# Banded attention: row statistics aggregated on VectorE, power -1/2 on GpSimd, and the next rows normalised between the two

## The chip, the cores and the metric

The kernel runs on one core of a Trainium2 chip. The metric is the device time of one launch in microseconds (us). Rows of the profile name the engines PE (TensorE matmul), PEld (TensorE weight load), DVE (VectorE), ACT (ScalarE), POOL (GpSimd) and SP (SyncE).

## What is computed

The reference applies four residual layers to x, 2 batches of 2048 tokens of 256 numbers each. Each layer gets the layer-normalised x:

```
x = x + attention_a(layernorm(x))       # banded attention, span 64, its output layer-normalised with ln_w, ln_b
x = x + ffn(layernorm(x))               # mixture of 8 experts, 2 chosen for a token
x = x + attention_b(layernorm(x))       # linear attention, 16 heads
x = x + ffn(layernorm(x))

def _layernorm(x, axis=-1, eps=1e-05):
    return (x - mean(x)) / sqrt(var(x) + eps)

# attention_a
qkv = x @ W_qkv + b_qkv
scores = q @ k^T / sqrt(C * 64) * band_mask          # no softmax
out = scores @ v
return (out - mean(out)) * rsqrt(var(out) + 1e-5) * ln_w + ln_b
```

The change touches attention_a alone. It needs three sets of row statistics: of x (to normalise it for the projections), of the attention's output, and of x after the residual (to normalise it for the first mixture layer).

## The kernel before

The program has four stages, one behind the other, with a barrier between: `attention` (0 to 207 us), `mixture(1)`, `linear_attention` (from about 520 us), `mixture(2)`. The 4096 tokens are 32 tiles of 128 rows, worked on in G = 8 groups of GT = 4 tiles. Everything below is in `attention`.

Each engine has its own program, written out by hand, and the engines meet at semaphores. All of them loop over g with a software pipeline, so in iteration g:

- **TensorE** (line 619 on) projects group g to q, k and v (`project`), transposes the rows of group g+1 (`turn`), computes scores and values of group g-1, transposes the normalised residual rows of group g-3 (`turn_1`) and their expert logits (`logits`).
- **ScalarE** (line 352 on) takes q and k from PSUM (line 376), normalises the residual rows of group g-3 (`normalise_1`, line 397, with a scale and the `shift` that VectorE computes), copies the transposed rows of group g+1 as their high part (`copy_rows`, line 367), rounds expert weights (line 381), and takes the attention's output (line 388).
- **VectorE** (line 436 on) has most of the small steps, in this order: `front(g+1)` normalises x of the next group (line 471); `measure_x(g+2)`, `keep_logits(g-4)` and `measure_out(g-2)` (bn_stats, lines 447 and 453); `moments_of` turns these statistics, and those of the residual from the iteration before, into means and reciprocal roots; `shift_of_residual` (line 476); `out_rows(g-2)` normalises the output (line 484), in iteration 9 `last_rows` instead (lines 492 and 496); `take_v(g)` (line 505); `masked(g-1, 0 and 1)` multiplies scores by the mask (lines 520 to 526); `left(g+1)` computes the low part of the transposed rows (line 512); `masked(g-1, 2 and 3)`; `measure_residual(g-2)` (line 459).
- **GpSimd** (line 582 on) adds a bias to x (`add_bias(g)`, line 590), subtracts rounded from staged expert weights (`left_of_weights(g-1)`, line 606, two instructions of 128x1024), and computes the residual of group g-2 (lines 595 and 600).
- **SyncE** moves x in and x and the normalised rows out, and stages the expert weights.

`moments` (line 162) is a helper on VectorE: 18 instructions on tiles of 128 x 4 to 12 that combine the even and odd halves that bn_stats leaves, then take an integer first guess of the reciprocal root and refine it three times, each instruction waiting for the one before it. `moments_of(lo, hi)` (line 461) calls it once an iteration. The statistics tile `a_st` has 12 columns of six numbers: 0 to 3 for x, 4 to 7 for the output, 8 to 11 for the residual. Since x's columns are used again by each group, `front(g+1)` has to read their means before the next moments are computed; it therefore stands at the head of the iteration.

```
461                 def moments_of(lo, hi):
463                     steps.wait()
464                     moments(dve, steps, hi - lo, of=st, at=lo)
```

The linear attention stage does the same task another way: `bn_aggr` gives mean and variance (line 1351), VectorE adds epsilon (line 1353), and GpSimd raises the sum to the power -1/2 (line 1322).

Of the kernel before, what the change touches and what calls it, by code (L numbers as in the profile page):

```python
# [18 lines left out]
ALU = mybir.AluOpType  # L19
# [3 lines left out]
P = 128  # L23
# [91 lines left out]
def _program(nc, ctx, x, w_qkv, bqkv_cols, b_qkv, ln_w, ln_b, wq_t, bq_cols, wk_t, b_k, wv_t, b_v, wo_t, b_o,  # L115
# [128 lines left out]
    def attention(logit):  # L244
        G = GROUPS
        with ExitStack() as c:
# [22 lines left out]
            st = sb("a_st", [P, 3 * GT, 6], c=c)  # L269
            shift = sb("a_shift", [P, GT], c=c)  # L270

# [8 lines left out]
            s_dve = sem("a_dve_steps")  # L280
            s_rows = sem("a_rows")
# [71 lines left out]
            def _(act):  # L353
# [36 lines left out]
                def normalise_1(g):  # L390

                    act.wait_ge(s_sh, g + 1)
                    if g >= 2:
                        act.wait_ge(s_rout[g % 2], 16 * (g // 2))
                        act.wait_ge(s_tt, g - 1)
                    for t in range(GT):
                        act.activation(rows1[:, g % 2, t, :], x_sb[:, g * GT + t, :], ACT.Identity,
                                       scale=rs[:, 2 * GT + t:2 * GT + t + 1], bias=shift[:, t:t + 1]).then_inc(s_rows1, 1)
# [37 lines left out]
            def _(dve):  # L436
# [6 lines left out]
                def measure_x(g):  # L443

                    dve.wait_ge(s_x[g], 16)
                    for t in range(GT):
                        steps.did(dve.bn_stats(st[:, t, :], x_sb[:, g * GT + t, :]))
# [13 lines left out]
                def moments_of(lo, hi):  # L461

                    steps.wait()
                    moments(dve, steps, hi - lo, of=st, at=lo)

                def front(g):

                    if g >= 2:
                        dve.wait_ge(s_xt, g - 1)
                    for t in range(GT):  # L470
                        dve.tensor_scalar(rows[:, g % 2, t, :], x_sb[:, g * GT + t, :], mean[:, t:t + 1], rs[:, t:t + 1],
                                          ALU.subtract, ALU.mult).then_inc(s_rows, 1)

                def shift_of_residual():

                    dve.scalar_tensor_tensor(shift[:, :], mean[:, 2 * GT:3 * GT], -1.0, rs[:, 2 * GT:3 * GT],
                                             ALU.mult, ALU.mult).then_inc(s_sh, 1)

                def out_rows(g):
# [3 lines left out]
                    for t in range(GT):  # L483
                        dve.tensor_scalar(n_sb[:, t, :], o_sb[:, g % 2, t, :], mean[:, GT + t:GT + t + 1], rs[:, GT + t:GT + t + 1],
                                          ALU.subtract, ALU.mult).then_inc(s_n, 1)

                def last_rows(g):
# [3 lines left out]
                    for t in range(GT):  # L491
                        dve.scalar_tensor_tensor(n_sb[:, t, :], o_sb[:, g % 2, t, :], mean[:, GT + t:GT + t + 1], lw[:, :],
                                                 ALU.subtract, ALU.mult).then_inc(s_n, 1)
                    for t in range(GT):
                        dve.wait_ge(s_n, GT * g + t + 1)
                        dve.scalar_tensor_tensor(x_sb[:, g * GT + t, :], n_sb[:, t, :], rs[:, GT + t:GT + t + 1], x_sb[:, g * GT + t, :],
# [40 lines left out]
                moments_of(0, GT)  # L537
# [7 lines left out]
                moments_of(0, GT)  # L545
                dve.wait_ge(s_cst, 16)
                dve.wait_ge(s_b, 16 * 6)
                for g in range(G + 3):
                    if g + 1 < G:
                        front(g + 1)  # L550
# [6 lines left out]
                    lo = 0 if g + 2 < G else GT if g < G + 2 else 2 * GT  # L557
                    hi = 3 * GT if g >= 3 else 2 * GT if g >= 2 else GT
                    if g >= 4:
                        dve.wait_ge(s_rows1, GT * (g - 3))  # L560
                    moments_of(lo, hi)
                    if g >= 3:
                        shift_of_residual()
                    if 2 <= g < G + 1:
                        out_rows(g - 2)
                    elif g == G + 1:
                        last_rows(g - 2)
                    if g < G:
                        take_v(g)
# [13 lines left out]
            def _(pool):  # L583
                pool.wait_ge(s_b, 16 * 6)
# [24 lines left out]
                for g in range(G + 1):  # L609
# [4 lines left out]
                    if g >= 2:  # L614
# [1069 lines left out]
```

## Time and profile before

| | us |
|---|---|
| median of 3 runs | 1018.15 |
| lowest and highest | 1016.22, 1021.11 |
| the profiled execution's own time | 1019.87 |
| its span in the profile | 1018.0 |
| TensorE busy (share of the span) | 855.6 (84%) |
| VectorE busy | 599.1 (59%) |
| GpSimd busy | 514.7 (51%) |
| ScalarE busy | 441.2 (43%) |
| mean granted TensorE clock | 0.911 of 2.4 GHz |

The span runs from the first to the last instruction of one profiled execution. Busy shares are averages over four stages with different limits, so the stage that is changed has to be looked at by itself. The profile's page cuts the span into 40 slices of 25.45 us; the attention stage is the first eight of them. "Idle before" in a row is the time for which an engine stood idle ahead of an instruction, and the arrow names what ended it. L numbers are lines of the kernel.

### The profile page before, as it was taken

Reading aid. Unit: us, or ns where it says so; the run is one execution under the profiler, and the core shown is the slowest. Engines: PE = TensorE matmul, PEld = TensorE weight load, DVE = VectorE, ACT = ScalarE, POOL = GpSimd, SP = SyncE. Lnnn points to the kernel's source line nnn. Section 1 sums busy time; section 2 is a strip of 40 time slices with the busy share of each in tenths; the row PEclk is TensorE's granted clock in tenths of the full one; section 3 lists DMA queues with packets and bytes.
Section 4 is the critical chain, followed back from the end, with each engine's and each line's share of the span. In section 5 each row is a group of like instructions: output and inputs, shape, how many; then the busy total and the mean of one; then the engine's idle time right before and its main releaser. Section 6 shows DMA issues by size and latency. Waiting matters only on the chain. (4 is left out here: it accounts for less than half of the span.)

```text
span 1018.0 us, 20029 instructions
## 1 busy us (share of the span) xinstructions
PE 855.6 (84%) x5560; PEld 765.5 (75%) x5560; DVE 599.1 (59%) x1569; ACT 441.2 (43%) x881; POOL 514.7 (51%) x352
## 2 busy tenths in 40 slices
PE   4899997433999999999538998998349999999994
PEld 4788997322999999989427777997239999989993
DVE  7886764482555556556335675774916556556552
ACT  2435553231555555555213332344325555555552
POOL 1457655003677787877411321110037777777873
PEclk9899998556999999999859999998559999999997
DMA  9544453185344444444342000333944444444443
GB/s 305 213 166 154 157 180 131 63 284 219 60 75 75 79 80 75 74 77 78 44 141 81 0 1 1 104 124 105 332 170 70 75 75 76 80 80 77 79 70 36
DMA packets 80769, 111.08 MB, mean 109 GB/s; under 512 B 15200, under 2 KB 67040, under 8 KB 80160
## 3 DMA queue, kind: packets, MB, share of 16 engines
q0 software_dynamic: 27264, 37.82, 22.9%
q1 hardware_dynamic: 50752, 70.19, 20.0%
q10 hardware_dynamic: 2656, 1.85, 0.7%
q8 instruction: 52, 0.85, 0.4%
q14 instruction: 45, 0.37, 0.1%
HBM read 62.62 MB, written 47.22 MB: 108 GB/s over the span
## 5 line engine op out<-in xcount | busy, mean ns | idle before, releaser
L985 POOL DMA_INDIRECT m_xg<-row_table,m_idx x142 | 160.4, 1130 | 167.1 <-issue 85.1
L1090 DVE TENSOR_TENSOR m_ht_lo<-m_ht,m_ht_hi 128x512 fp32r<-128x512 f32 x142 | 98.5, 694 | 147.9 <-ACT m_ht L1042 147.9
L1041 ACT ACTIVATE m_ht_hi<-bank 128x512 fp32r<-128x512 f32 x142 | 85.0, 599 | 207.6 <-PE bank L1138 207.5
L992 POOL DMA_INDIRECT sum<-m_y_sc,m_idx x71 | 115.2, 1623 | 43.2 <-SPq L1014 22.2
L992 POOL DMA_INDIRECT out_x<-m_y_sc,m_idx x71 | 113.8, 1603 | 42.2 <-SPq L1014 23.2
L234 PE MATMUL bank<-w_hi,m_xt_hi 128*128 x284 | 102.7, 443 | 1.1 <-ACT m_xt_hi L1028 1.1
L234 PE MATMUL bank<-w_hi,m_ht_hi 128*128 x568 | 102.0, 301 | 1.5 <-ACT m_ht_hi L1041 1.5
L1076 DVE TENSOR_TENSOR m_h<-bank,m_b 128x512 f32<-128x512 f32 x142 | 97.2, 684 | 5.6 <-PE bank L239 5.5
L1084 DVE TENSOR_TENSOR m_y<-bank,m_b 128x256 f32<-128x256 f32 x142 | 60.3, 425 | 58.2 <-PE bank L239 57.7
L239 PE MATMUL bank<-w_hi,m_ht_lo 128*128 x568 | 90.6, 281 | 0.0
L239 PE MATMUL bank<-w_hi,m_xt_lo 128*128 x284 | 90.2, 399 | 0.0
L236 PE MATMUL bank<-m_w_lo,m_ht_hi 128*128 x568 | 89.9, 280 | 0.0
L236 PE MATMUL bank<-m_w_lo,m_xt_hi 128*128 x284 | 89.7, 397 | 0.0
L1138 PE MATMUL bank<-cst,m_h 128*128 128x128 f32 x568 | 85.9, 274 | 1.0 <-DVE m_h L1076 0.9
L1042 ACT ACTIVATE m_ht<-bank 128x512 f32<-128x512 f32 x142 | 84.1, 593 | 0.0
L1028 ACT ACTIVATE m_xt_hi<-bank 128x256 fp32r<-128x256 f32 x142 | 54.7, 385 | 60.4 <-PE bank L1104 42.4
L1104 PE MATMUL bank<-cst,m_xg 128*128 128x128 f32 x284 | 55.2, 276 | 28.8 <-DMA m_xg<-row_table,m_idx 28.8
L234 PEld LDWEIGHTS bank<-w_hi,m_ht_hi 128*128 128x128 f32 x568 | 76.6, 190 | 2.1 <-issue 1.9
L239 PEld LDWEIGHTS bank<-w_hi,m_ht_lo 128*128 128x128 f32 x568 | 76.8, 188 | 0.4 <-DVE m_ht_lo L1090 0.2
L236 PEld LDWEIGHTS bank<-m_w_lo,m_ht_hi 128*128 128x128 f32 x568 | 76.9, 188 | 0.0
L1104 PEld LDWEIGHTS bank<-cst,m_xg 128*128 128x128 f32 x284 | 40.1, 142 | 48.8 <-DMA m_xg<-row_table,m_idx 29.2
L1063 DVE TENSOR_TENSOR m_xt_lo<-bank,m_xt_hi 128x256 fp32r<-128x256 f32 x142 | 59.0, 416 | 28.0 <-ACT m_xt_hi L1028 27.9
(200 smaller groups left out, 1694.6 us busy)
## 6 DMA issues: line engine op xcount, KB each, us to landing
m_w_lo<-w_low SPq DMA_DIRECT2D x8, 2048.0 KB, 13.1
a_stage<-in_w SPq DMA_DIRECT2D x16, 512.0 KB, 4.2
w_low<-a_stage SPq DMA_DIRECT2D x16, 512.0 KB, 2.9
a_x_sb<-in_x SPq DMA_DIRECT2D x8, 512.0 KB, 9.5
sum<-a_x_sb SPq DMA_DIRECT2D x8, 512.0 KB, 2.9
row_table<-a_rows_sb SPq DMA_DIRECT2D x8, 512.0 KB, 3.3
m_b<-in_b SPq DMA_DIRECT2D x2, 2048.0 KB, 15.9
b_x_sb<-sum SPq DMA_DIRECT2D x8, 512.0 KB, 3.7
```

What stands on the lines that cost most here:

```text
L234: pe.matmul(to, hi(k), w_hi(k), start=(k == 0), stop=False)
L236: pe.matmul(to, hi(k), w_lo(k), start=False, stop=False)
L239: mm = pe.matmul(to, lo(k), w_hi(k), start=False, stop=(k == chunks - 1))
L985: pool.indirect_dma_start(xg[s % RING][:, :], None, table, bass.IndirectOffsetOnAxis(idx[:, s:s + 1], 0)).then_inc(s_g[s % RING], 16)
L992: pool.indirect_dma_start(total, bass.IndirectOffsetOnAxis(idx[:, s:s + 1], 0), y_sc[s % RING][:, :], None, compute_op=ALU.add).then_inc(s ...
L1041: act.activation(ht_hi[:, :, :], in_bank, ACT.Gelu).then_inc(f_ghi, 1)
L1042: act.activation(ht[:, :, :], in_bank, ACT.Gelu).then_inc(f_gelu, 1)
L1076: dve.tensor_tensor(h_sb[:, :], bank[1][:, :], b1_sb[:, ds(now, 1), :].rearrange("p a n -> p (a n)"), ALU.add).then_inc(f_hb, 1)
L1084: dve.tensor_tensor(y_sb[:, :], bank[3][:, 0:D], b2_sb[:, ds(before, 1), :].rearrange("p a n -> p (a n)"), ALU.add).then_inc(f_yb, 1)
L1090: dve.tensor_tensor(ht_lo[:, :, :], ht[:, :, :], ht_hi[:, :, :].bitcast(F32), ALU.subtract).then_inc(f_glo, 1)
L1104: mm = pe.transpose(bank[0][:, k * P:(k + 1) * P], xg[r][:, k * P:(k + 1) * P], ident)
L1138: mm = pe.transpose(bank[2][:, k * P:(k + 1) * P], h_sb[:, k * P:(k + 1) * P], ident)
```

## The change

`moments` is no longer called in this stage. `variances(lo, hi)` takes its place: one `bn_aggr` for each column and one addition of epsilon, after which VectorE raises a semaphore. GpSimd has a new step `roots(n, lo, hi)`, a single power -1/2 on the same 4 to 12 columns. It stands behind `left_of_weights` and ahead of `residual` in GpSimd's loop, which now has G + 3 = 11 iterations instead of 9; the first two roots stand ahead of the loop and of its wait for the biases. The statistics tile gets four more columns, so that x of odd groups (12 to 15) and of even groups (0 to 3) no longer share any; `span(g)` gives the columns of an iteration.

On VectorE `front(g+1)` moves from the head of the iteration to behind `variances`; then VectorE waits for this iteration's root, and the output rows follow. `shift_of_residual` moves from ahead of the output rows (or last rows) to behind them. The number of DMAs and their order are the same.

```diff
--- before.py
+++ after.py
@@ -266,8 +266,21 @@
             o_sb = sb("o_sb", [P, 2, GT, D], c=c)
             n_sb = sb("n_sb", [P, GT, D], c=c)
             zeros = sb("zeros", [P, ROW], c=c)
-            st = sb("a_st", [P, 3 * GT, 6], c=c)
+            st = sb("a_st", [P, 4 * GT, 6], c=c)
             shift = sb("a_shift", [P, GT], c=c)
+            mean_var = sb("a_mean_var", [P, 4 * GT, 2], c=c)
+            var_eps = sb("a_var_eps", [P, 4 * GT], c=c)
+            rsq = sb("a_rsqrt", [P, 4 * GT], c=c)
+            minus_half = sb("a_minus_half", [P, 4 * GT], c=c)
+
+            def of_x(g):
+
+                return 3 * GT * (g % 2)
+
+            def span(g):
+
+                return (0 if g + 2 < G and g % 2 == 0 else 2 * GT if g == G + 2 else 3 * GT if g == 1 else GT,
+                        GT if g == 0 else 2 * GT if g == 2 else 4 * GT if g + 2 < G and g % 2 else 3 * GT)
 
             s_x = [sem(f"a_x{g}") for g in range(G)]
             s_id, s_cst, s_w, s_b = sem("a_identity"), sem("a_constants"), sem("a_weights"), sem("a_small_weights")
@@ -278,6 +291,7 @@
             s_zero = sem("a_zeroed")
             s_z = sem("a_zeros_out")
             s_dve = sem("a_dve_steps")
+            s_power, s_var, s_rsq = sem("a_exponent"), sem("a_variances"), sem("a_rsqrts_ready")
             s_rows = sem("a_rows")
             s_whi, s_wlo = sem("a_w_hi_ready"), sem("a_w_lo_ready")
             s_xt, s_xhi, s_xlo = sem("a_xt_psum"), sem("a_xn_hi_ready"), sem("a_xn_lo_ready")
@@ -395,7 +409,7 @@
                         act.wait_ge(s_tt, g - 1)
                     for t in range(GT):
                         act.activation(rows1[:, g % 2, t, :], x_sb[:, g * GT + t, :], ACT.Identity,
-                                       scale=rs[:, 2 * GT + t:2 * GT + t + 1], bias=shift[:, t:t + 1]).then_inc(s_rows1, 1)
+                                       scale=rsq[:, 2 * GT + t:2 * GT + t + 1], bias=shift[:, t:t + 1]).then_inc(s_rows1, 1)
 
                 def take_turned(g):
 
@@ -444,7 +458,7 @@
 
                     dve.wait_ge(s_x[g], 16)
                     for t in range(GT):
-                        steps.did(dve.bn_stats(st[:, t, :], x_sb[:, g * GT + t, :]))
+                        steps.did(dve.bn_stats(st[:, of_x(g) + t, :], x_sb[:, g * GT + t, :]))
 
                 def measure_out(g):
 
@@ -458,22 +472,25 @@
                         dve.wait_ge(s_res, GT * g + t + 1)
                         steps.did(dve.bn_stats(st[:, 2 * GT + t, :], x_sb[:, g * GT + t, :]))
 
-                def moments_of(lo, hi):
+                def variances(lo, hi):
 
                     steps.wait()
-                    moments(dve, steps, hi - lo, of=st, at=lo)
+                    for i in range(lo, hi):
+                        steps.did(dve.bn_aggr(mean_var[:, i, :], st[:, i, :]))
+                    steps.wait()
+                    dve.tensor_scalar(var_eps[:, lo:hi], mean_var[:, lo:hi, 1], LN_EPS, None, ALU.add).then_inc(s_var, 1)
 
                 def front(g):
 
                     if g >= 2:
                         dve.wait_ge(s_xt, g - 1)
                     for t in range(GT):
-                        dve.tensor_scalar(rows[:, g % 2, t, :], x_sb[:, g * GT + t, :], mean[:, t:t + 1], rs[:, t:t + 1],
+                        dve.tensor_scalar(rows[:, g % 2, t, :], x_sb[:, g * GT + t, :], mean_var[:, of_x(g) + t, 0:1], rsq[:, of_x(g) + t:of_x(g) + t + 1],
                                           ALU.subtract, ALU.mult).then_inc(s_rows, 1)
 
                 def shift_of_residual():
 
-                    dve.scalar_tensor_tensor(shift[:, :], mean[:, 2 * GT:3 * GT], -1.0, rs[:, 2 * GT:3 * GT],
+                    dve.scalar_tensor_tensor(shift[:, :], mean_var[:, 2 * GT:3 * GT, 0], -1.0, rsq[:, 2 * GT:3 * GT],
                                              ALU.mult, ALU.mult).then_inc(s_sh, 1)
 
                 def out_rows(g):
@@ -481,7 +498,7 @@
                     if g >= 1:
                         dve.wait_ge(s_res, GT * g)
                     for t in range(GT):
-                        dve.tensor_scalar(n_sb[:, t, :], o_sb[:, g % 2, t, :], mean[:, GT + t:GT + t + 1], rs[:, GT + t:GT + t + 1],
+                        dve.tensor_scalar(n_sb[:, t, :], o_sb[:, g % 2, t, :], mean_var[:, GT + t, 0:1], rsq[:, GT + t:GT + t + 1],
                                           ALU.subtract, ALU.mult).then_inc(s_n, 1)
 
                 def last_rows(g):
@@ -489,11 +506,11 @@
                     dve.wait_ge(s_res, GT * g)
                     dve.wait_ge(s_xb, g + 1)
                     for t in range(GT):
-                        dve.scalar_tensor_tensor(n_sb[:, t, :], o_sb[:, g % 2, t, :], mean[:, GT + t:GT + t + 1], lw[:, :],
+                        dve.scalar_tensor_tensor(n_sb[:, t, :], o_sb[:, g % 2, t, :], mean_var[:, GT + t, 0:1], lw[:, :],
                                                  ALU.subtract, ALU.mult).then_inc(s_n, 1)
                     for t in range(GT):
                         dve.wait_ge(s_n, GT * g + t + 1)
-                        dve.scalar_tensor_tensor(x_sb[:, g * GT + t, :], n_sb[:, t, :], rs[:, GT + t:GT + t + 1], x_sb[:, g * GT + t, :],
+                        dve.scalar_tensor_tensor(x_sb[:, g * GT + t, :], n_sb[:, t, :], rsq[:, GT + t:GT + t + 1], x_sb[:, g * GT + t, :],
                                                  ALU.mult, ALU.add).then_inc(s_res, 1)
 
                 def take_v(g):
@@ -534,7 +551,8 @@
                                       bg_sb[:, :].unsqueeze(1).to_broadcast([P, GT, EXPERTS]), ALU.add).then_inc(s_lgs, 1)
 
                 measure_x(0)
-                moments_of(0, GT)
+                variances(0, GT)
+                dve.wait_ge(s_rsq, 1)
                 front(0)
                 dve.wait_ge(s_whi, 1)
                 dve.tensor_tensor(w_lo[:, :, 0:2 * D], w_sb[:, :, 0:2 * D], w_hi[:, :, 0:2 * D].bitcast(F32), ALU.subtract).then_inc(s_wlo, 1)
@@ -542,29 +560,30 @@
                 dve.wait_ge(s_whi, 2)
                 dve.tensor_tensor(w_lo[:, :, 2 * D:3 * D], w_sb[:, :, 2 * D:3 * D], w_hi[:, :, 2 * D:3 * D].bitcast(F32), ALU.subtract).then_inc(s_wlo, 1)
                 measure_x(1)
-                moments_of(0, GT)
+                variances(3 * GT, 4 * GT)
                 dve.wait_ge(s_cst, 16)
                 dve.wait_ge(s_b, 16 * 6)
                 for g in range(G + 3):
-                    if g + 1 < G:
-                        front(g + 1)
                     if g + 2 < G:
                         measure_x(g + 2)
                     if g >= 4:
                         keep_logits(g - 4)
                     if 2 <= g < G + 2:
                         measure_out(g - 2)
-                    lo = 0 if g + 2 < G else GT if g < G + 2 else 2 * GT
-                    hi = 3 * GT if g >= 3 else 2 * GT if g >= 2 else GT
                     if g >= 4:
                         dve.wait_ge(s_rows1, GT * (g - 3))
-                    moments_of(lo, hi)
-                    if g >= 3:
-                        shift_of_residual()
+                    variances(*span(g))
+                    if g + 1 < G:
+                        dve.wait_ge(s_rsq, g + 2)
+                        front(g + 1)
+                    if g >= 2:
+                        dve.wait_ge(s_rsq, g + 3)
                     if 2 <= g < G + 1:
                         out_rows(g - 2)
                     elif g == G + 1:
                         last_rows(g - 2)
+                    if g >= 3:
+                        shift_of_residual()
                     if g < G:
                         take_v(g)
                     if 1 <= g <= G:
@@ -581,7 +600,13 @@
 
             @block.gpsimd
             def _(pool):
-                pool.wait_ge(s_b, 16 * 6)
+                pool.memset(minus_half[:, :], -0.5).then_inc(s_power, 1)
+                pool.wait_ge(s_power, 1)
+
+                def roots(n, lo, hi):
+
+                    pool.wait_ge(s_var, n + 1)
+                    pool.tensor_tensor(rsq[:, lo:hi], var_eps[:, lo:hi], minus_half[:, lo:hi], ALU.pow).then_inc(s_rsq, 1)
 
                 def add_bias(g):
 
@@ -606,12 +631,16 @@
                         pool.tensor_tensor(stage[:, q, :].bitcast(F32R), stage[:, q, :], of_expert(hi, e).bitcast(F32),
                                            ALU.subtract).then_inc(s_left, 1)
 
-                for g in range(G + 1):
+                roots(0, 0, GT)
+                roots(1, 3 * GT, 4 * GT)
+                pool.wait_ge(s_b, 16 * 6)
+                for g in range(G + 3):
                     if g < G:
                         add_bias(g)
                     if 1 <= g <= EXPERTS:
                         left_of_weights(g - 1)
-                    if g >= 2:
+                    roots(g + 2, *span(g))
+                    if 2 <= g <= G:
                         residual(g - 2)
 
             @block.tensor
```

## Rows read from the trace of the kernel before

**Rows 1.** TensorE in order of time, instructions behind idle time: start us, us, engine, line
```profile
15.01 1.19 PE L234 MATMUL bank<-a_xn_hi,a_w_hi 128*128 128x512 f32 x2 [2.10 <-DVE a_xn_lo L512]
29.30 1.19 PE L234 MATMUL bank<-a_xn_hi,a_w_hi 128*128 128x512 f32 x2 [3.47 <-DVE a_xn_lo L512]
78.37 0.70 PE L677 MATMUL bank<-v_sb,sc 128*128 128x256 f32 x2 [2.75 <-DVE sc L526]
169.89 1.22 PE L677 MATMUL bank<-v_sb,sc 128*128 128x256 f32 x2 [5.17 <-DVE sc L526]
187.49 1.97 PE L217 MATMUL bank<-cst,a_rows_sb 128*128 128x128 f32 x8 [7.10 <-ACT a_rows_sb L397]
```
**Rows 2.** ScalarE in order of time: the second q chunk of iterations 3, 4, 5
```profile
67.47 0.69 ACT L376 ACTIVATE q_t<-bank,bqk 128x512 f32<-128x512 f32 x1 [0.61 <-PE bank L239]
...
90.98 0.69 ACT L376 ACTIVATE q_t<-bank,bqk 128x512 f32<-128x512 f32 x1 [0.61 <-PE bank L239]
...
109.91 0.69 ACT L376 ACTIVATE q_t<-bank,bqk 128x512 f32<-128x512 f32 x1 [0.62 <-PE bank L239]
```
**Rows 3.** VectorE in order of time: first moments instruction, and front behind the last
```profile
6.38 0.17 DVE L175 TENSOR_TENSOR ra<-a_st 128x4 f32<-128x4 f32 x1
...
9.44 1.38 DVE L471 TENSOR_SCALAR a_rows_sb<-a_x_sb,mean,rs 128x256 f32<-128x256 f32 x4
```
**Rows 4.** VectorE and GpSimd in order of time, start of the linear attention stage
```profile
521.34 0.38 DVE L1351 BATCH_NORM_AGGREGATE b_mean_var<-st 128x2 f32<-128x6 f32 x4
521.76 0.17 DVE L1353 TENSOR_SCALAR b_var_eps<-b_mean_var 128x4 f32<-128x4 f32 x1
522.08 1.05 POOL L1322 TENSOR_TENSOR b_rsqrt<-b_var_eps,b_minus_half 128x4 f32<-128x4 f32 x1 [7.01 <-DVE b_var_eps L1353]
523.17 1.39 DVE L1361 TENSOR_SCALAR b_rows_sb<-b_x_sb,b_mean_var,b_rsqrt 128x256 f32<-128x256 f32 x4 [1.24 <-POOL b_rsqrt L1322]
```
**Rows 5.** Groups by line on GpSimd: busy us, mean ns of one
```profile
L1316 POOL MEMSET b_minus_half<- 128x4 f32 x1 | 0.1, 105 | 0.0
```
**Rows 6.** Busy time by stretch (PE first, PEclk granted clock), and two gaps of TensorE
```profile
29.30:35.00 5.70, 5.70 (x14) 4.45 (x15) 5.67 (x9) 0.89 (x2) 4.83 (x3) 0.50 1.07 399
...
542.12:548.00 5.88, 5.88 (x19) 4.66 (x20) 3.95 (x15) 1.02 (x2) 2.58 (x2) 0.71 0.56 169
...
542.12 0.73 PE L234 MATMUL bank<-b_w_hi,b_xn_hi 128*128 128x512 f32 x2 [2.40 <-ACT b_xn_hi L1252]
555.58 0.72 PE L234 MATMUL bank<-b_w_hi,b_xn_hi 128*128 128x512 f32 x2 [0.70 <-ACT b_xn_hi L1252]
```
**Rows 7.** GpSimd and VectorE in order of time, iteration 3
```profile
63.88 4.80 POOL L606 TENSOR_TENSOR a_stage<-a_stage,w_hi 128x1024 fp32r<-128x1024 f32 x2
...
64.59 4.87 DVE L471 TENSOR_SCALAR a_rows_sb<-a_x_sb,mean,rs 128x256 f32<-128x256 f32 x4
...
76.71 1.28 DVE L505 TENSOR_TENSOR v_sb<-bank,bv_sb 128x512 f32<-128x512 f32 x2
77.91 0.28 DVE L523 TENSOR_TENSOR sc<-bank,cst 128x128 f32<-128x128 f32 x1
```
**Rows 8.** GpSimd and TensorE in order of time, iteration 5
```profile
106.82 2.40 POOL L606 TENSOR_TENSOR a_stage<-a_stage,w_hi 128x1024 fp32r<-128x1024 f32 x1 [2.02 <-ACT w_hi L381]
...
115.30 1.03 PE L217 MATMUL bank<-cst,a_rows_sb 128*128 128x128 f32 x8
```
**Rows 9.** VectorE in order of time, iteration 8: first moments instruction, output rows
```profile
164.53 0.55 DVE L175 TENSOR_TENSOR ra<-a_st 128x8 f32<-128x8 f32 x1
...
168.13 1.38 DVE L484 TENSOR_SCALAR n_sb<-o_sb,mean,rs 128x256 f32<-128x256 f32 x4
```
**Rows 10.** VectorE in order of time, iteration 9: last rows, and what follows them
```profile
185.26 1.67 DVE L492 SCALAR_TENSOR_TENSOR n_sb<-o_sb,mean,lw 128x256 f32<-128x256 f32 x4
...
188.43 1.40 DVE L459 BATCH_NORM_STATS2 a_st<-a_x_sb 128x6 f32<-128x256 f32 x4
```
**Rows 11.** GpSimd in order of time, its first instruction on data
```profile
12.06 2.35 POOL L590 TENSOR_TENSOR a_x_sb<-a_x_sb,lb 128x1024 f32<-128x1024 f32 x1 [11.63 <-DMA bg_sb<-in_bg]
```

## The prediction

> **What bounds the kernel now.** I read the page's 40 slices first: the attention stage fills the first eight, and TensorE is busy nearly all the time in the middle of them. So a cheaper VectorE program can pay only where TensorE stands idle or runs slowly because of VectorE. The chain that ended last doesn't help, because it reaches back only to the second mixture stage. I therefore listed TensorE's gaps in order of time [rows 1]: five gaps before 190 us, of 2.10, 3.47, 2.75, 5.17 and 7.10 us. Four of them end with a VectorE result, the fifth with ScalarE's rows, which wait for VectorE's shift. The last view is the pace of the loop, read from ScalarE's second take of a q chunk in iterations 3, 4 and 5 [rows 2]: 23.51 us from the first to the second, 18.93 us from the second to the third, with the same TensorE work in both. So one stall costs 23.51 - 18.93 = 4.6 us with the slow clock behind it, and iterations 4 to 7 run at TensorE's pace.
>
> **What is removed.** 13 calls of the moments helper, 18 small VectorE instructions each. From the first of them to the first row of front is 9.44 - 6.38 = 3.06 us, for 4 columns [rows 3]; a call on 12 columns is hardly longer.
>
> **What is added.** The linear attention stage of this kernel already does the new thing on 4 columns [rows 4]: four aggregations 0.38 us (so about 0.075 us for each further one), the addition of epsilon 0.17 us, then GpSimd's power 0.15 us after that ends, 1.05 us long, and VectorE continues 0.04 us behind it. Together with the 0.04 us between statistics and sums, a 4-column call takes 0.42 + 0.04 + 0.17 + 0.15 + 1.05 + 0.04 = 1.87 us, so it saves 1.2 us where VectorE waits for it. In the loop the power has up to 8 or 12 columns. No row shows that. The lower end is 1.05 us for any width, the upper end for 12 columns is three times that, 3.15 us. A GpSimd memset of 4 columns takes 0.105 us [rows 5], so almost all of the 1.05 us is arithmetic, and I take 0.10 + 0.235 us a column: 2.0 us for 8, 2.9 us for 12. The semaphore waits that are added on VectorE have behind them, in order, front, the rows of the output, the shift, take_v and the masks, and TensorE waits for the last three of these through v and the scores. On GpSimd the root is queued behind both weight subtractions, and the residual behind the root.
>
> **Start.** Project(0) begins at 15.01 us, at the end of the chain moments, front, transposes, copy, rest. All of it moves up by 1.2 us: the weights (copied 9.90 to 10.96 us) are there in time. Gain 1.2 us.
>
> **First gap of the loop.** TensorE waits 3.47 us before 29.30 us [rows 1] for the rest of the second row group, which VectorE reaches late, after a second call of moments that was also held up by a GpSimd addition. In the new order that call is over some 4 us earlier, and VectorE waits for ScalarE's copy only. Then the gap is the one that the same chain has at 15.01 us with VectorE free, 2.10 us. Gain 1.4 us. The clock: behind the gap of 3.47 us the granted clock is 0.50 for 5.70 us, 1.2 GHz throughout, 0.50 x 5.70 = 2.8 us lost. Behind a gap of 2.40 us in the linear attention stage it is 0.71 on the mean of 5.88 us, 1.7 us lost [rows 6]. I take the difference, 1.1 us of gain, with 0 and 2.8 us as ends.
>
> **Iteration 3, the stall at 78.37 us.** The first four rows of front take 4.87 us instead of 1.38 us, because two weight subtractions run on GpSimd from 63.88 to 68.68 us; then follow statistics, moments, output rows (1.38 us in every iteration [rows 9]), take_v and the mask, and TensorE starts 0.46 us after the mask does [rows 7]. New: statistics come first (bn_stats isn't held up by GpSimd), so all 8 of them and the 12 aggregations lie under the weight work. At 68.7 us epsilon is added, at about 68.9 us both the power and front are ready to run. If these two exclude one another, front ends at 68.9 + 2.9 + 1.4 = 73.2 us, the output rows end 1.3 us and the shift 0.1 us later, and the mask starts after 1.2 us of take_v at 75.8 us; TensorE starts at 76.3 us, and not at 78.37 us. It was free at 75.62 us, so 0.7 us of gap is left. A gap of 0.70 us left the clock alone [rows 6]. Gain 4.6 - 0.7 = 3.9 us; 4.6 us with a short power or no exclusion, 3.6 us with 3.15 us.
>
> Whether a power holds front up is not shown by a row; weight subtractions do [rows 7], and I take it for the same. The Trainium skill has a rule on it ("SBUF — State Buffer", Who interferes with whom): a VectorE instruction in a two-port mode and a GpSimd instruction exclude each other for the whole instruction, whichever came first, and it counts tensor_scalar from SBUF to SBUF among those that can. By it iteration 3 gives 3.9 us, without it 4.6 us.
>
> **Iterations 4 to 7.** In iteration 5 the second weight subtraction ends at 109.22 us, and moments start behind it [rows 8]. New: epsilon by 109.7 us, front and power done by 109.7 + 1.4 + 2.9 = 114.0 us. TensorE turns these rows at 115.30 us [rows 8], so 1.3 us are in hand. ScalarE's normalising, now behind front and the output rows, ends at about 117.9 us and delays its copy by 1.5 us; the turn that needs this comes at about 120.6 us. VectorE stands idle several times in each iteration on top of that. Cost nothing; without this cover the cost would be the lateness itself in each of four iterations.
>
> **Iteration 8.** Moments begin at 164.53 us, output rows at 168.13 us [rows 9]. New: 8 aggregations from 164.47 us, 0.68 us, epsilon 0.2 us, 0.15 + 2.0 + 0.05 us: 167.55 us. Gain 0.6 us (0.3 to 1.5).
>
> **Iterations 9 and 10, a loss.** The shift stood ahead of the last rows; now it is behind them, and these take 188.43 - 185.26 = 3.2 us [rows 10]. ScalarE, TensorE's turn at 187.49 us, and logits hang on that shift, with nothing beside them. Before, 3.2 us of moments; now 0.04 + 0.68 + 0.2 + 0.15 + 2.0 + 0.05 = 3.1 us: nothing gained there. With 3.2 us of last rows in between, less the 0.1 us, that is -3.1 us (-2.2 us with a flat power). The last call, 4 columns, gives back 1.2 us. Sum -1.9 us.
>
> **Sum.** 1.2 + 1.4 + 1.1 + 3.9 + 0.6 - 1.9 = 6.3 us. The profiled run took 1019.87 us with a span of 1018.0 us; the median of three is 1018.15 us, so 6.3 us (0.6%) off it gives 1011.9 us. All in favour: power flat, clock kept: 1.2 + 1.4 + 2.8 + 4.6 + 1.5 - 1.0 = 10.5 us, 1007.7 us. All against: 1.2 + 1.4 + 0 + 3.6 + 0.3 - 2.1 = 4.4 us, 1013.8 us.
>
> **Rivals.**
> *The stall of iteration 3 only gets shorter.* That front took 4.87 us [rows 7] means that its rows wait one by one. If root and front alternate badly, or normalising and the copy behind the late shift hold TensorE's next turn, 2 us of gap stay and with them 1.7 us of slow clock: iteration 3 gives 0.9 us and the sum 3.3 us, 1014.9 us. For it: three engines wait on one result there. Against: some 2 us of statistics and aggregations go under the weight work.
> *The first root starts late.* GpSimd's first instruction on data begins at 12.06 us, for it waited for a bias [rows 11]; what it could have done before then isn't shown. If it could not run before, root(0) ends at 13.1 us instead of 8.2 us and project(0) starts 3.7 us later than now. Sum -3.7 + 1.4 + 1.1 + 3.9 + 0.6 - 1.9 = 1.4 us, 1016.8 us. Against: the first power of the later stage took 1.05 us like the others [rows 4]. The Trainium skill ("GPSIMD Engine Reference", Instruction dispatch) puts about 6 us of code loading on the first call of a freshly loaded function; from the configuration at 0.8 us that would be over before the root is due, and from the first call it would be this rival.
> *Slower: the wide power becomes the bound.* If it takes over 4.2 us for 12 columns, front(g+1) is later than TensorE's turn in iterations 3 to 6. At 6 us: TensorE waits 3.8 us in iteration 3, and its clock falls, -1; iterations 4 to 6 stall 1.8 us each with up to 1.7 us of slow clock, -10; iteration 8 -1.4; the end -4 with the wide power ahead of the shift. Sum about -13 us, 1031 us. The sign turns at about 4.4 us. Against: it needs more than three times the 4-column time.
>
> **Chances.** Forecast 0.62; shorter stall 0.20; late root 0.07; slower 0.07; the rest 0.04. About 0.5%, 5.1 us, which is a time of 1013.1 us, is what a measurement of this kernel can tell from no change. Faster by more: 0.56 from the forecast, 0.05 from the shorter stall: 0.61. Within: 0.06 + 0.14 + 0.07 + 0.03: 0.30. Slower: 0.09. The range from 1007.5 to 1016.5 us leaves out the slow end, most of the late root, and little else.
>
> **What would show it.** A power of 12 columns at 2.9 us; project(0) at 13.8 us, project(1) at 26.7 us with a short stretch of slow clock; no gap over 1 us from there to iteration 8; the last gap but one longer by 3 us with last rows between root and shift. It is wrong if wide powers are over 4 us, if first GpSimd work starts after 8 us, or if gaps show up before transposes in iterations 4 to 7.

## The result

The changed kernel takes 1010.93 us (median of 5, 1007.34 to 1011.16) where the kernel before takes 1018.04 us in the same comparison (median of 5); the ratio is 0.9923, with a 95% interval from 0.9898 to 0.9949. The change makes the kernel 0.8% faster, 7.1 us between the medians. 1011.9 us was forecast.

The profiled execution took 1010.61 us with a span of 1008.8 us, 9.2 us less than before. The attention stage can be compared more closely, since the same last instruction ends it in both profiles (the eighth addition of the logits' bias): it starts at 206.49 us before and at 198.09 us after, 8.4 us earlier. The first view is the order of time on TensorE, instructions behind idle time, and answers to [rows 1]:

```profile
13.77 1.19 PE L234 MATMUL bank<-a_xn_hi,a_w_hi 128*128 128x512 f32 x2 [2.10 <-DVE a_xn_lo L529]
27.09 0.70 PE L234 MATMUL bank<-a_xn_hi,a_w_hi 128*128 128x512 f32 x2 [2.10 <-DVE a_xn_lo L529]
161.11 1.22 PE L706 MATMUL bank<-v_sb,sc 128*128 128x256 f32 x2 [4.26 <-DVE sc L543]
180.44 1.97 PE L217 MATMUL bank<-cst,a_rows_sb 128*128 128x128 f32 x8 [9.74 <-ACT a_rows_sb L411]
```

The stall of iteration 3 is gone without a rest: there is no gap between 27.09 and 161.11 us. The gap ahead of the last turn but one has grown from 7.10 to 9.74 us. The pace of the loop says the same. These are ScalarE's takes of the second q chunk in iterations 3, 4 and 5, as in [rows 2]:

```profile
64.20 0.69 ACT L390 ACTIVATE q_t<-bank,bqk 128x512 f32<-128x512 f32 x1 [0.61 <-PE bank L239]
...
83.12 0.69 ACT L390 ACTIVATE q_t<-bank,bqk 128x512 f32<-128x512 f32 x1 [0.62 <-PE bank L239]
...
102.04 0.69 ACT L390 ACTIVATE q_t<-bank,bqk 128x512 f32<-128x512 f32 x1 [0.62 <-PE bank L239]
```

Iteration 3 takes 83.12 - 64.20 = 18.92 us, as long as iteration 4; it was 23.51 us.

Next, VectorE and GpSimd in iteration 3 of the changed kernel, in order of time; it answers to [rows 7]:

```profile
62.86 2.40 POOL L631 TENSOR_TENSOR a_stage<-a_stage,w_hi 128x1024 fp32r<-128x1024 f32 x1 [0.96 <-ACT w_hi L395]
...
64.06 0.91 DVE L479 BATCH_NORM_AGGREGATE a_mean_var<-a_st 128x2 f32<-128x6 f32 x12
65.00 0.29 DVE L481 TENSOR_SCALAR a_var_eps<-a_mean_var 128x12 f32<-128x12 f32 x1
65.20 1.37 DVE L488 TENSOR_SCALAR a_rows_sb<-a_x_sb,a_mean_var,a_rsqrt 128x256 f32<-128x256 f32 x4
...
65.37 2.37 POOL L609 TENSOR_TENSOR a_rsqrt<-a_var_eps,a_minus_half 128x12 f32<-128x12 f32 x1
...
67.77 1.38 DVE L501 TENSOR_SCALAR n_sb<-o_sb,a_mean_var,a_rsqrt 128x256 f32<-128x256 f32 x4 [1.20 <-POOL a_rsqrt L609]
69.07 0.15 DVE L493 SCALAR_TENSOR_TENSOR a_shift<-a_mean_var,a_rsqrt 128x4 f32<-128x4 f32 x1
```

The twelve aggregations run under the weight subtraction (62.86 to 65.26 us), and the addition of epsilon is held until it ends: 0.29 us instead of 0.17 us. Then front and the power run side by side: four rows in 1.37 us, their normal length, inside a power of 2.37 us. VectorE still waits 1.20 us for the root, and the output rows follow.

The end of the stage, VectorE in order of time, answers to [rows 10]:

```profile
170.74 0.19 DVE L549 TENSOR_TENSOR logit<-bank,bg_sb 128x32 f32<-128x32 f32 x1 [1.73 <-PE bank L729]
...
174.95 1.67 DVE L509 SCALAR_TENSOR_TENSOR n_sb<-o_sb,a_mean_var,lw 128x256 f32<-128x256 f32 x4 [1.76 <-POOL a_rsqrt L609]
176.54 1.66 DVE L513 SCALAR_TENSOR_TENSOR a_x_sb<-n_sb,a_rsqrt,a_x_sb 128x256 f32<-128x256 f32 x4
178.12 0.15 DVE L493 SCALAR_TENSOR_TENSOR a_shift<-a_mean_var,a_rsqrt 128x4 f32<-128x4 f32 x1
...
187.20 0.19 DVE L549 TENSOR_TENSOR logit<-bank,bg_sb 128x32 f32<-128x32 f32 x1 [7.61 <-PE bank L729]
```

The shift that ScalarE and TensorE wait for stands 178.12 - 174.95 = 3.2 us behind the root, with the last rows in between. This is the loss that the forecast named.

By these times the gain adds up like this: start 1.24 us (15.01 to 13.77 us), first gap and its clock 2.0 us (the take of q in iteration 2 comes 3.27 us earlier in all), iteration 3 4.6 us, iteration 8 1.8 us (the logits' bias of group 5 moves from 180.43 to 170.74 us, 9.69 us in all, of which 7.86 us were there in iteration 4), the end -1.3 us. Sum 8.4 us.

### The profile page after: what moved, and what is told of

It reads as the page before. It is cut to its first block and busy times, and to the rows that moved or that the text cites. A ratio compares the mean times of both kernels' runs of the same rounds, so it can differ in the third digit from the quotient of the medians.

```text
span 1008.8 us, 19929 instructions
## 1 busy us (share of the span) xinstructions
PE 853.1 (85%) x5560; PEld 764.5 (76%) x5560; DVE 570.2 (57%) x1444; ACT 441.4 (44%) x881; POOL 535.1 (53%) x366
```

## The experiments

Each one is an edit of the changed kernel. For "attention ends" I read the start of the same last instruction in each profile: 206.49 us for the kernel before, 198.09 us for the changed one. The rest of the program, which no edit touches, took between 805.7 and 813.3 us in the profiled executions (span less that start), and the end of the stage leaves that scatter out. It has some of its own. Four of these kernels (the changed one, and those of the first and the last two experiments) run the same code up to iteration 2, and ScalarE's second take of q there comes at 47.96, 48.66, 47.42 and 47.57 us. So two profiles of the same code can be 1.2 us apart, and for a difference of 1 us I compare the steps of the loop.

**Shift ahead of the last rows.**

```diff
                     if g >= 2:
                         dve.wait_ge(s_rsq, g + 3)
+                    if g >= 3:
+                        shift_of_residual()
                     if 2 <= g < G + 1:
                         out_rows(g - 2)
                     elif g == G + 1:
                         last_rows(g - 2)
-                    if g >= 3:
-                        shift_of_residual()
```

> The shift of the residual is computed right behind the wait for the root, ahead of output rows and last rows, as in the kernel before. My theory: in iteration 9 of the changed kernel the last rows (3.2 us) stand between root and shift with nothing beside them, so the run comes out 3.2 us under the changed kernel, some 1007.7 us, 10 us under the kernel before, and ScalarE's last but one normalising starts at about 175.1 us instead of 178.3 us. Rival (the tail hides the shift behind other work): no difference from the changed kernel, 1010.9 us.

Measured: 1007.27 us, ratio 0.9895 (0.9875 to 0.9915); attention ends at 195.77 us. VectorE in order of time:

```profile
171.58 0.19 DVE L549 TENSOR_TENSOR logit<-bank,bg_sb 128x32 f32<-128x32 f32 x1 [1.73 <-PE bank L729]
...
175.80 0.16 DVE L493 SCALAR_TENSOR_TENSOR a_shift<-a_mean_var,a_rsqrt 128x4 f32<-128x4 f32 x1 [1.76 <-POOL a_rsqrt L609]
175.89 1.67 DVE L509 SCALAR_TENSOR_TENSOR n_sb<-o_sb,a_mean_var,lw 128x256 f32<-128x256 f32 x4
...
184.89 0.19 DVE L549 TENSOR_TENSOR logit<-bank,bg_sb 128x32 f32<-128x32 f32 x1 [4.42 <-PE bank L729]
```

From one logits' bias to the next it is 13.31 us instead of 16.46 us: 3.15 us, the length of the last rows. (This execution came 0.84 us later into that stretch; so the stage's end shows 2.3 us.) The rival, that the tail hides the shift, is out. Moving the shift back gives back what the new order cost.

**Front back at the head of the iteration.**

```diff
                 for g in range(G + 3):
+                    if g + 1 < G:
+                        dve.wait_ge(s_rsq, g + 2)
+                        front(g + 1)
                     if g + 2 < G:
                         measure_x(g + 2)
...
                     variances(*span(g))
-                    if g + 1 < G:
-                        dve.wait_ge(s_rsq, g + 2)
-                        front(g + 1)
```

> Front goes back to the head of the iteration, statistics and power stay as changed. My theory: most of the gain of iteration 3 is the cheaper statistics, the order gives only what front hides under the power. In iteration 3 the mask comes about 1.0 us later than in the changed kernel (72.5 us instead of 71.5 us), the gap is under 1 us, the clock stays, and the run is 1 us over the changed kernel: 1012 us. Rival (the order removed the stall): the stall and slow clock of iteration 3 come back, 3 to 4.6 us, 1014 to 1015.5 us.

Measured: 1012.63 us, ratio 0.9937 (0.9917 to 0.9958), by which it can't be told from the changed kernel; but attention ends at 201.82 us, 3.7 us later. Of these, 0.4 us are there in iteration 2 already, within the scatter; 3.2 us come in two steps of 1.6 us, in iterations 4 and 5. In time, 1012.63 us lies with the theory (1012 us) and not with the rival (1014 us or more); in the stage the size is the rival's, and the place is neither's: both had named iteration 3. The two new gaps of TensorE:

```profile
93.11 0.70 PE L706 MATMUL bank<-v_sb,sc 128*128 128x256 f32 x2 [1.40 <-DVE sc L543]
113.60 0.70 PE L706 MATMUL bank<-v_sb,sc 128*128 128x256 f32 x2 [1.35 <-DVE sc L543]
```

There is none in iteration 3. VectorE and GpSimd in order of time show why it stalls an iteration later:

```profile
59.84 2.39 POOL L631 TENSOR_TENSOR a_stage<-a_stage,w_hi 128x1024 fp32r<-128x1024 f32 x1
61.76 1.59 DVE L488 TENSOR_SCALAR a_rows_sb<-a_x_sb,a_mean_var,a_rsqrt 128x256 f32<-128x256 f32 x4
63.29 2.40 POOL L631 TENSOR_TENSOR a_stage<-a_stage,w_hi 128x1024 fp32r<-128x1024 f32 x1 [1.06 <-ACT w_hi L395]
...
78.14 4.75 POOL L631 TENSOR_TENSOR a_stage<-a_stage,w_hi 128x1024 fp32r<-128x1024 f32 x2
78.88 4.81 DVE L488 TENSOR_SCALAR a_rows_sb<-a_x_sb,a_mean_var,a_rsqrt 128x256 f32<-128x256 f32 x4
...
87.76 2.28 POOL L609 TENSOR_TENSOR a_rsqrt<-a_var_eps,a_minus_half 128x12 f32<-128x12 f32 x1 [4.87 <-DVE a_var_eps L481]
```

In iteration 3 front falls for the most part between two weight subtractions and takes 1.59 us; in iteration 4 the two subtractions come back to back and it takes 4.81 us. So the new place of front is worth more than the 1.4 us of cover under the power. From iteration 2 on, front no longer meets the weight subtractions (1.37 or 1.38 us for four rows in each iteration); in iteration 1 it still does, 3.52 us from 29.45 us on, where the kernel has no stall.

**Root on VectorE, order as changed.**

```diff
-                    dve.tensor_scalar(var_eps[:, lo:hi], mean_var[:, lo:hi, 1], LN_EPS, None, ALU.add).then_inc(s_var, 1)
+                    v, r, a, b, h = (t[:, lo:hi] for t in (var_eps, rsq, ra, rb, half))
+                    steps.chain(dve.tensor_scalar(v, mean_var[:, lo:hi, 1], LN_EPS, None, ALU.add))
...
+                    last.then_inc(s_rsq, 1)
...
-                    roots(g + 2, *span(g))
```

> Same order and same aggregation, but the root is computed on VectorE with the integer guess and three refinements of the kernel before (11 small instructions, about 2.2 us), nothing on GpSimd. My theory: iteration 3 loses about 0.2 us only, since 1.0 us of slack stands before its first mask; the start loses 1.0 us, iterations 8 and 9 0.4 us each, the last call 1.0 us: 3 us over the changed kernel, 1014 us. Rival (the gain comes from GpSimd doing the root): all 7 us are gone, 1018 us. Other rival (GpSimd's power is no faster than VectorE): 1011 us.

Measured: 1014.68 us, ratio 0.9964 (0.9946 to 0.9982); attention ends at 202.57 us, 4.5 us later than in the changed kernel. TensorE's gaps in order of time:

```profile
14.62 0.77 PE L234 MATMUL bank<-a_xn_hi,a_w_hi 128*128 128x512 f32 x1 [2.10 <-DVE a_xn_lo L539]
27.91 0.70 PE L234 MATMUL bank<-a_xn_hi,a_w_hi 128*128 128x512 f32 x2 [2.10 <-DVE a_xn_lo L539]
162.68 1.22 PE L713 MATMUL bank<-v_sb,sc 128*128 128x256 f32 x2 [4.75 <-DVE sc L553]
```

The start loses 0.85 us, iteration 3 has no gap, and the gap of iteration 8 grows by 0.5 us. So the stall of iteration 3 goes without GpSimd's power too; the power pays at the places where VectorE has nothing else to do. The forecast was 3 us, in four places, and these come to 2.9 us: 0.85 us at the start, 0.5 us in iteration 8, 0.5 us in iteration 9 (a gap of 10.25 us instead of 9.74 us) and 1.1 us at the last call (5.25 us instead of 4.16 us). Another 1.3 us are clock: behind the gap of iteration 8 the granted clock is 0.51 on the mean of 5.92 us, and 0.73 in the changed kernel. The profile of the run "The last group's statistics" below has 0.50 there behind the changed kernel's own gap of 4.26 us, so these 1.3 us can't be put down to the root.

**Both undone.**

The edits of the two runs before, together. Aggregation and the separate columns are left of the change, and one thing more, which the expectation overlooks: the shift still stands behind the output rows and last rows.

> Both undone: root on VectorE as in e3 and front at the head of the iteration as in e2; only bn_aggr and the separate columns of x are left of the change. If the two parts add: attention ends at 198.1 + 3.7 + 4.5 = 206.3 us in its profile, the time of the kernel before, 1018 us. If one part alone removes most of the stall of iteration 3 (they overlap): the stall comes back whole only here, 4.6 us on top of the single losses, or the end is later than in the kernel before. If aggregation is worth something by itself: 1 us or more under the kernel before.

Measured: 1019.91 us, ratio 1.0016 (1.0004 to 1.0027); attention ends at 206.84 us, 0.35 us later than in the kernel before (206.49 us). The stall of iteration 3 is back, in TensorE's order of time:

```profile
75.91 0.70 PE L713 MATMUL bank<-v_sb,sc 128*128 128x256 f32 x2 [2.25 <-DVE sc L553]
```

The near tie at the end is the sum of a gain and a loss. VectorE in order of time, logits of groups 5 and 6, first in this run and then in the kernel before:

```profile
177.89 0.19 DVE L559 TENSOR_TENSOR logit<-bank,bg_sb 128x32 f32<-128x32 f32 x1 [1.73 <-PE bank L736]
...
182.60 1.67 DVE L519 SCALAR_TENSOR_TENSOR n_sb<-o_sb,a_mean_var,lw 128x256 f32<-128x256 f32 x4
...
185.77 0.16 DVE L503 SCALAR_TENSOR_TENSOR a_shift<-a_mean_var,a_rsqrt 128x4 f32<-128x4 f32 x1
...
194.85 0.19 DVE L559 TENSOR_TENSOR logit<-bank,bg_sb 128x32 f32<-128x32 f32 x1 [7.61 <-PE bank L736]
```

```profile
180.43 0.19 DVE L532 TENSOR_TENSOR logit<-bank,bg_sb 128x32 f32<-128x32 f32 x1 [1.73 <-PE bank L700]
...
194.25 0.19 DVE L532 TENSOR_TENSOR logit<-bank,bg_sb 128x32 f32<-128x32 f32 x1 [4.42 <-PE bank L700]
```

Up to the logits of group 5 this run is 2.5 us ahead of the kernel before. Then 16.96 us pass instead of 13.82 us: 3.1 us are lost, the length of the last rows (182.60 to 185.77 us) that stand ahead of the shift, as in the first experiment. The last call is 0.25 us shorter. So aggregation with the separate columns is worth some 2.8 us by itself, and the late shift takes them back. No run has aggregation with the shift in its old place; the 2.8 us are read from the parts of this one.

The four ends are 198.1 us (both), 201.8 us (power only), 202.6 us (order only), 206.8 us (neither). The parts together give 8.7 us, and one by one 3.7 + 4.5 = 8.2 us. Scatter and clock are in these numbers: 0.4 us in the 3.7 us, 1.3 us in the 4.5 us, and the same 1.3 us in the 8.7 us, since the granted clock behind the gap of iteration 8 is 0.52 with both undone. So the 8.4 us of the whole change are 8.7 us of power and order, 2.8 us of aggregation, and -3.1 us of late shift. Power and order nearly add, though not place by place: each alone removes the gap of iteration 3, and the one without the order brings new gaps in iterations 4 and 5.

**The power twice.**

```diff
+                    pool.tensor_tensor(rsq_too[:, lo:hi], var_eps[:, lo:hi], minus_half[:, lo:hi], ALU.pow)
                     pool.tensor_tensor(rsq[:, lo:hi], var_eps[:, lo:hi], minus_half[:, lo:hi], ALU.pow).then_inc(s_rsq, 1)
```

> Each root is computed twice on GpSimd, first into a spare tile, so a root of 12 columns takes 4.7 us instead of 2.3 us, one of 4 columns 2.0 us. The rival of the prediction (front waits for the power, so TensorE's turn is late from 4.2 us on): gaps of TensorE ahead of its transposes in iterations 3 to 6, 0.5 us or more each with part of the slow clock. Theory after the first traces (a power doesn't hold front up): no gap ahead of the transposes; VectorE's wait for the root grows by 2.3 us, the first mask of iteration 3 is 1.4 us late and those of iterations 4 and 5 0.2 us, so a gap ahead of values in iteration 3; start 1.0, iterations 8 and 9 1.6 each, last call 1.0 us. Attention ends 7 to 9 us later than in the changed kernel, the run takes 1018 to 1020 us.

Measured: 1017.1 us, ratio 0.9990 (0.9977 to 1.0003); attention ends at 204.78 us, 6.7 us later than in the changed kernel. TensorE in order of time:

```profile
74.49 0.70 PE L708 MATMUL bank<-v_sb,sc 128*128 128x256 f32 x2 [1.27 <-DVE sc L544]
165.05 1.22 PE L708 MATMUL bank<-v_sb,sc 128*128 128x256 f32 x2 [5.87 <-DVE sc L544]
```

GpSimd in order of time, iteration 3:

```profile
66.81 2.37 POOL L610 TENSOR_TENSOR a_rsqrt_too<-a_var_eps,a_minus_half 128x12 f32<-128x12 f32 x1
69.16 2.27 POOL L611 TENSOR_TENSOR a_rsqrt<-a_var_eps,a_minus_half 128x12 f32<-128x12 f32 x1
```

The root of 12 columns now takes 71.43 - 66.81 = 4.6 us, over the 4.2 us that the slower rival named as its point, and yet no transposes wait in iterations 3 to 6. A late root delays the output rows, v and the masks, not front. Twice the power costs 6.7 of the 8.4 us that the stage had gained, a little less than the 7 to 9 us that were expected. (Two powers in a row are not one long instruction; that a power doesn't hold front up is shown by the next run.)

**Power at work before front.**

```diff
                     if g + 1 < G:
+                        steps.did(dve.bn_stats(spare_st[:, :], cst[:, 0:D]))
                         dve.wait_ge(s_rsq, g + 2)
                         front(g + 1)
```

> One more bn_stats (0.33 us) on VectorE between the addition of epsilon and front, so that the power is at work before front's first row. If a running power holds front up for its whole length: front's first row in iterations 4 and 5 takes some 2.3 us and the output rows start 1.4 us or more behind the end of the power. If not: four rows of 0.40 us each in 1.4 us, output rows within 0.1 us of the end of the power, and no more than 0.3 us lost anywhere.

One execution, 1011.01 us; attention ends at 198.76 us. VectorE and GpSimd in iteration 4, in order of time:

```profile
83.44 0.42 DVE L578 BATCH_NORM_STATS2 a_spare_st<-cst 128x6 f32<-128x256 f32 x1
83.61 2.28 POOL L611 TENSOR_TENSOR a_rsqrt<-a_var_eps,a_minus_half 128x12 f32<-128x12 f32 x1 [0.63 <-DVE a_var_eps L482]
83.77 1.36 DVE L489 TENSOR_SCALAR a_rows_sb<-a_x_sb,a_mean_var,a_rsqrt 128x256 f32<-128x256 f32 x4
85.92 1.39 DVE L502 TENSOR_SCALAR n_sb<-o_sb,a_mean_var,a_rsqrt 128x256 f32<-128x256 f32 x4 [0.78 <-POOL a_rsqrt L611]
```

The power started 0.16 us ahead of front, and front's four rows take 1.36 us, all within it. A running power doesn't hold front up.

**The last group's statistics ahead of the logits.** The edit of the first experiment, and:

```diff
-                    if g >= 4:
+                    if 4 <= g < G + 2:
                         keep_logits(g - 4)
...
                         shift_of_residual()
+                    if g == G + 2:
+                        keep_logits(g - 4)
```

> As e1, and in iteration 10 the statistics, root and shift of the last group come before VectorE waits for the logits of the group before. My theory: the last normalising then runs beside TensorE's logits of group 6, at about 181.6 us instead of 189.2 us; the stage ends 4 us earlier than in e1, 7.3 us under the changed kernel: 1003.6 us. Rival (TensorE's transposes and logits at the slow clock fill that time anyway): as e1, 1007.7 us.

Measured: 1000.67 us, ratio 0.9839 (0.9815 to 0.9863); attention ends at 191.46 us, 4.3 us before the first experiment and 6.6 us before the changed kernel. VectorE in order of time:

```profile
180.59 0.38 DVE L479 BATCH_NORM_AGGREGATE a_mean_var<-a_st 128x2 f32<-128x6 f32 x4
182.29 0.16 DVE L493 SCALAR_TENSOR_TENSOR a_shift<-a_mean_var,a_rsqrt 128x4 f32<-128x4 f32 x1 [1.12 <-POOL a_rsqrt L611]
184.91 0.19 DVE L549 TENSOR_TENSOR logit<-bank,bg_sb 128x32 f32<-128x32 f32 x1 [2.45 <-PE bank L731]
191.46 0.19 DVE L549 TENSOR_TENSOR logit<-bank,bg_sb 128x32 f32<-128x32 f32 x1 [6.36 <-PE bank L731]
```

The last shift is ready before the logits of the group before, so ScalarE's last normalising runs under TensorE's logits. The distance of the last two lines is 6.55 us where it was 10.89 us. The 4 us that were expected of the stage are there; the run as a whole is 6.6 us under the first experiment, and what the other 2.3 us are stays open: the intervals of the two ratios are 2 us or more to either side.

**Masks first in iteration 8.** The last edit, and:

```diff
                         measure_out(g - 2)
+                    if g == G:
+                        masked(g - 1, 0)
+                        masked(g - 1, 1)
...
-                    if 1 <= g <= G:
+                    if 1 <= g < G:
                         masked(g - 1, 0)
                         masked(g - 1, 1)
```

> As e4, and in iteration 8, where nothing is projected, the first two masks come ahead of the aggregation, so that TensorE doesn't wait for the output rows. My theory: the gap of 4.26 us ahead of values is gone, a gap of some 2.7 us ahead of the turn of normalised rows takes its place, and part of the slow clock goes: 3 to 4.4 us under e4, 996.5 to 997.7 us. Rival (the chain root, shift, normalising, turn ends last in iteration 8 anyway): as e4, 1000.7 us.

Measured: 997.02 us, ratio 0.9799 (0.9784 to 0.9814); attention ends at 187.38 us. TensorE in order of time:

```profile
161.78 1.09 PE L217 MATMUL bank<-cst,a_rows_sb 128*128 128x128 f32 x8 [2.34 <-ACT a_rows_sb L411]
174.07 1.97 PE L217 MATMUL bank<-cst,a_rows_sb 128*128 128x128 f32 x8 [6.90 <-ACT a_rows_sb L411]
```

The gap of 4.26 us ahead of values is replaced by one of 2.34 us ahead of the turn, 4.1 us come off, and this version is the fastest: 2.0% under the kernel before. Part of the 4.1 us is clock: behind its gap the run before had a granted clock of 0.50 on the mean of 5.92 us, this one has full clock behind 161.78 us. With the 0.71 that three other profiles show behind the gap of 4.26 us, the stage would have gained some 1.2 us less.

## Why the prediction held, point by point

- **Start.** Forecast 1.2 us, measured 1.24 us. Root and front came as forecast, 7.12 and 8.21 us. The rival of a late first root is out: GpSimd's first power began 0.15 us after epsilon and took 1.05 us. The code loading that the Trainium skill describes ("GPSIMD Engine Reference", Instruction dispatch) is not to be seen at this call.
- **First gap.** Forecast 1.4 us and 1.1 us of clock, measured 2.0 us together. The gap is 2.10 us as forecast, and the granted clock behind it 0.71 on the mean of 5.91 us, as behind the 2.40 us gap of [rows 6]. What is missing are 0.4 us in project(0): four pairs of its matmuls take 1.05 to 1.19 us instead of some 0.62 us, where it was three before; the granted clock of this stretch is given as 1.00, so the cause stays open. These sizes vary from profile to profile of the same code (the 47.42 to 48.66 us above). The gap is 2.10 us with both parts undone too, so it doesn't need the new order, as the forecast had it: aggregation and the separate columns are enough.
- **Iteration 3.** Forecast 3.9 us, measured 4.6 us. **The step that failed** is that a power holds front up. It made the forecast 0.7 us too small. The Trainium skill's rule ("SBUF — State Buffer", Who interferes with whom) is that of a VectorE instruction in a two-port mode and a GpSimd instruction the one that comes first holds the other for the whole instruction. For weight subtractions this case agrees (front 4.81 us in 4.75 us of them); for the power the traces differ (front 1.37 us, and 1.36 us with the power 0.16 us ahead), and the measurement decides.
- **Width of the power.** Forecast 2.0 us for 8 columns and 2.9 us for 12; measured 1.65 and 2.28 us, so 0.37 us and 0.16 us a column. A memset was a bad guide to the fixed part.
- **Iterations 4 to 7.** Forecast nothing, measured nothing.
- **Iteration 8.** Forecast 0.6 us, measured 1.8 us: a term that was mis-sized. The gap shrank by 0.9 us (5.17 to 4.26 us): the 0.6 us forecast, and 0.35 us since the power was shorter. The other 0.9 us are clock, which I had left out: the granted clock is 0.73 on the mean of the 5.89 us after the gap, and before the change it was 0.57 there (0.16 x 5.89 = 0.9 us). That they count for the change is in part luck: behind the same gap of 4.26 us three other profiles have 0.71 and one has 0.50.
- **Iterations 9 and 10.** Forecast -1.9 us, measured -1.3 us; the mechanism is confirmed by the first experiment and by the run with both undone. The shorter power accounts for 0.35 us of the difference, and the last call gave back 1.4 us instead of 1.2 us.
- **Sum.** Forecast 6.3 us; 8.4 us in the profiled stage, 7.1 us between the medians. The terms were off by 0.7, 1.2 and 0.6 us one way and by 0.5 us the other, and the medians lie closer together than the profiled stages do. That 1011.9 us is within 1 us of the measured time is in part luck.
- **The rivals.** The stall that only gets shorter did not happen in the changed kernel, but with front at the head it moved to iterations 4 and 5. The wide power as a bound was priced through a wrong wait: doubling the power shows losses at the start, at values and at the end, and none at the transposes.

## What to carry to other kernels

Where one engine's small step is late, price not only its instructions but what they collide with: here the place of front relative to GpSimd's long instructions was worth 3.2 us in two iterations, and cheaper statistics by themselves some 2.8 us, no more than one late shift took back. When a step is moved, follow every reader of what it makes through the first and last iterations, where there is no other work to hide under; one line in the last but one iteration cost 3.2 us, and the reorderings of the last three iterations that were found that way took 10.7 us off the end of the stage, more than the change did. To tell parts that overlap, undo each alone and all together, and check that nothing of the change is left in by oversight: a tie can be a gain and a loss. Compare step by step within the stage rather than at the end of the program.

## What the runs showed of the hardware

- GpSimd's power -1/2 takes 1.01 us for 4 columns, 1.65 us for 8, 2.28 us for 12 on 128 partitions. It takes a little longer where front's first row is ahead of it (1.25 us for 4, 2.37 us for 12), and 2.28 us as without front where the power is ahead; front's rows aren't longer in either case (1.36 to 1.38 us for four). Subtractions of 128x1024 on GpSimd hold the same four rows: 4.81 us under two of them.
- The length of a gap of TensorE doesn't fix the clock behind it. After gaps of 1.27, 1.40 and 1.35 us the granted clock stayed at full 2.4 GHz for the next 6 us. After the gap of 2.10 us ahead of project(1) it was 0.71 on the mean in the changed kernel and full in the profile with the last group's statistics first (28.16 to 34.10 us). After 2.25 us (both parts undone) it was 0.72, after 2.34 us (masks first) full. After the gap of 4.26 us ahead of values it was 0.73 in the changed kernel, 0.71 with the shift first and 0.50 with the statistics first. What tells these cases apart stays open; a part of any difference of 1 us between two profiles can be this.
